# An audio tower on one core: the second attention layer as one stream of items, longer hand-overs between engines, and the exponent's bias made by ScalarE

## The chip, the cores and the metric

The kernel is written in Bass for one core of one Trainium2 chip. The metric is device time in microseconds of one execution. The engines are named as the profile names them: PE (TensorE, with PEld for its weight loads), DVE (VectorE), ACT (ScalarE), POOL (GpSimd) and SP (SyncE, here only a queue that issues DMAs). Each has its own instruction stream, runs it in order, and waits on semaphores; the kernel writes every wait itself.

## What is computed

Four sequences of 746 frames (padded to 750, six tiles of 125 rows each, 24 tiles in all), 128 channels, all in fp32:

```python
h = tdnn(x)                                        # 5-frame patches @ W, relu, batch norm
h = h + attention0(layernorm(h))                   # 8 heads, rope, causal mask with every third key left out
h = h + product_key_memory(layernorm(h))           # per row: 8 heads x top 8 of 128x128 keys,
                                                   # 64 gathered rows of two 16384x128 tables
h = h + attention1(layernorm(h))                   # conv over 3 frames, 8 heads, each query keeps its top 16 of 746 scores
h = h + experts(layernorm(h))                      # 8 experts, top-2 gates multiply the hidden layer, gelu
```

In attention1 each row of scores s becomes `exp(SCALE1*s - SCALE1*max)` for its sixteen largest scores and zero elsewhere; the negative bias `-SCALE1*max` is the column `negmax`.

## The kernel before

An **item** is one head of one tile of queries. Layer 0 has 192 items, layer 1 has 192; eight items make a tile, 48 a sequence. An item of layer 0 goes PE (scores) - DVE (mask and maximum) - ACT (exp) - PE (transposes) - ACT (`move`) - PE (values). An item of layer 1 goes PE (scores) - ACT (`copy_scores`) - DVE (`top16`: two times MAX8 and MATCH_REPLACE8, with the bias after the first maximum) - ACT (`exp_all`) - DVE (one product that keeps the sixteen) - PE - ACT - PE. After the eighth item a tile is **handed over**: ACT copies it out (`finish_copy`), PE turns it (`finish_turn`), DVE divides (`finish_divide`), PE turns back (`finish_back`), ACT moves it, PE projects (`finish_out`), DVE adds it to `h_tok` (`finish_add`).

The memory works in **groups**, one per tile of 125 rows, 24 in all. POOL gathers 64 rows per token in four chunks of 16 indirect DMAs into four ring buffers; DVE takes dot products of a chunk (`pk_dots`), ACT scales it (`pk_up`), PE sums its 16 pieces (`pk_sum`) and thereby frees the chunk's buffer (`ring_free`), DVE adds the sum (`pk_add`).

Everything is ordered by a global step number k, written out by hand. A group takes eight steps: its search for keys (`rank_piece`) eight, and its mixing (`mix_steps`) the ten from k = 8g+4 to 8g+13. Layer 0's items are spread over the steps up to k = 51, 3.3 a step (`ticks0`). Layer 1 follows by sequence: sequence b is projected (`project1`, all three projections in one step) at k = 8(6b+5)+13 and the next two, and its 54 ticks (48 items and 6 to drain) are spread over the 48 steps behind it (`ticks1`), so that every eighth step has two. The pipeline of items drains at the end of each sequence. The last sequence runs when the memory is done, by itself ("alone"): there the product that keeps the sixteen is replaced by a second exponential on ACT and a subtraction on POOL. Then the last tiles are prepared for the experts, all engines meet (`arrived`, `go_pe`, `go_act`), and the experts run: 6 groups of 500 tokens by 32 chunks of hidden units. Banks of PSUM are shared through semaphores: `take(bk)` makes PE wait until the bank is free; BANK_X and BANK_Y serve the rank search, the projections and the hand-overs of layer 1.

## Time and profile before

| | us |
|---|---|
| median of 3 runs | 3179.3 (3174.24 to 3180.58) |
| the profiled execution | 3174.37 |
| its span, first to last instruction | 3172.5 |

| engine | busy us | share of the span |
|---|---|---|
| PE | 2352.6 | 74% |
| DVE | 2116.8 | 67% |
| POOL | 1815.9 | 57% |
| ACT | 1531.4 | 48% |

The mean granted clock of PE is 0.848 of full speed. No engine is busy throughout; shares are means over stages that have different limits, so the stages have to be read one by one. Durations come from the one profiled execution; waits are named by the line that waits, and the line that it waited at in the same engine's queue ("PEq L383" is PE's own queue standing at line 383, which is the wait in `take`).

### The profile page before, as it was taken

How to read it: one execution, taken by the hardware profiler on the slowest of the kernel's cores; microseconds unless marked ns; L12 is line 12 of the kernel's file. 1: busy time of each engine (PE TensorE's matmuls, PEld its weight loads, DVE VectorE, ACT ScalarE, POOL GpSimd, SP SyncE). 2: the span in 40 equal slices, each digit the busy share in tenths (PEclk: the TensorE clock that was granted, in tenths of full speed). 3: DMA queues.
4: the chain of work that ended last, by engine and by line, in shares of the span. 5: the costliest groups of instructions: out<-in, count | busy, mean ns of one | idle time of the engine just before them, and what ended most of it. 6: DMA issues, size and time to landing. Idle time of an engine off the chain costs nothing. (4 is left out here: it accounts for less than half of the span.)

```text
span 3172.5 us, 46035 instructions
## 1 busy us (share of the span) xinstructions
PE 2352.6 (74%) x12128; PEld 1615.1 (51%) x12128; DVE 2116.8 (67%) x8119; ACT 1531.4 (48%) x3271; POOL 1815.9 (57%) x1780
## 2 busy tenths in 40 slices
PE   5688788878567767757776676667767777769998
PEld 3455555656455555545554554455555444534443
DVE  3445646454588788859778885887885555647776
ACT  2335454545345434534454454435544445536665
POOL 0244647466666666677667667766664122227776
PEclk7789988989689788867888886788888788879999
DMA  3122323233223333333333333323332100000000
GB/s 64 39 72 67 92 64 99 64 94 91 85 84 95 92 90 91 93 103 94 91 87 100 90 92 101 99 83 94 94 93 66 57 1 2 1 1 4 4 7 7
DMA packets 91892, 217.86 MB, mean 69 GB/s; under 512 B 37665, under 2 KB 40892, under 8 KB 91398
## 3 DMA queue, kind: packets, MB, share of 16 engines
q0 software_dynamic: 73728, 201.42, 22.1%
q1 hardware_dynamic: 17503, 13.49, 1.7%
q8 instruction: 102, 1.67, 0.2%
q14 instruction: 137, 1.11, 0.1%
q10 hardware_dynamic: 422, 0.16, 0.0%
HBM read 210.35 MB, written 1.53 MB: 67 GB/s over the span
## 5 line engine op out<-in xcount | busy, mean ns | idle before, releaser
L1643 POOL DMA_INDIRECT arena<-in_tables,idx x1536 | 1498.4, 976 | 929.5 <-POOLq L1640 468.4
L444 PE MATMUL psum<-att,v_b 125*17 125x125 f32 x3392 | 524.0, 310 | 46.2 <-PEq L440 40.8
L429 PE MATMUL psum<-ident,att 125*125 125x125 f32 x1696 | 313.3, 319 | 315.0 <-PEq L423 312.0
L889 ACT ACTIVATE arena<-arena,vals 125x128 f32<-125x128 f32 x1536 | 464.9, 390 | 34.7 <-ACTq L885 30.0
L429 PEld LDWEIGHTS psum<-ident,att 125*125 125x125 f32 x1696 | 262.9, 220 | 415.5 <-issue 404.9
L444 PEld LDWEIGHTS psum<-att,v_b 125*17 125x17 f32 x3392 | 341.6, 110 | 161.7 <-issue 69.6
L552 PE MATMUL psum<-arena,ident 125*125 125x128 f32 x3072 | 379.5, 284 | 4.1 <-PEq L550 3.9
L552 PEld LDWEIGHTS psum<-arena,ident 125*125 125x125 f32 x3072 | 364.9, 197 | 27.7 <-issue 26.1
L414 PE MATMUL psum<-QK,q_slot 128*125 128x512 f32 x384 | 250.0, 738 | 146.3 <-PEq L412 146.3
L794 ACT ACTIVATE att<-att,negmax 125x746 f32<-125x746 f32 x144 | 131.8, 916 | 465.6 <-ACTq L793 465.3
L1339 DVE CUSTOM_DVE_ANT_0 arena<-arena,xn 125x128 f32<-125x128 f32 x1536 | 340.1, 286 | 7.8 <-DVEq L1077 4.9
L1659 POOL TENSOR_TENSOR att<-att 128x500 f32<-128x500 f32 x192 | 238.7, 1246 | 132.7 <-POOLq L1658 132.1
L1115 DVE CUSTOM_DVE_ANT_0 att<-psum,stage 125x375 f32<-125x375 f32 (+3 forms) x192 | 100.9, 526 | 303.8 <-DVEq L1112 298.6
L1619 DVE TENSOR_TENSOR att<-psum,arena 128x1000 f32<-128x1000 f32 x192 | 230.3, 1200 | 103.8 <-DVEq L1618 103.7
L1068 ACT ACTIVATE att<-att,cols 128x1000 f32<-128x1000 f32 x192 | 215.6, 1129 | 102.2 <-ACTq L1067 102.2
L1653 POOL TENSOR_TENSOR att<-att,stage 125x746 f32<-125x746 f32 x48 | 78.6, 1637 | 285.9 <-POOLq L1651 285.9
L782 ACT ACTIVATE att<-att,negmax 125x375 f32<-125x375 f32 (+3 forms) x192 | 112.8, 588 | 264.1 <-ACTq L781 263.6
L1130 DVE MAX8 m<-att 125x8 f32<-125x746 f32 x144 | 134.6, 935 | 94.2 <-DVEq L1121 94.1
L737 PE MATMUL psum<-att,arena 128*128 128x500 f32 x384 | 192.9, 584 | 5.8 <-PEq L736 5.7
L722 PE MATMUL psum<-xT,arena 128*128 128x500 f32 x384 | 194.0, 588 | 0.8 <-PEq L716 0.8
L409 PE MATMUL psum<-QK,q_slot 128*125 128x375 f32 (+3 forms) x384 | 186.1, 571 | 0.0
L789 ACT COPY att<-psum 125x746 f32<-125x746 f32 x192 | 150.1, 782 | 57.5 <-ACTq L787 56.7
(173 smaller groups left out, 3315.2 us busy)
## 6 DMA issues: line engine op xcount, KB each, us to landing
arena<-in_tables,idx POOLq DMA_INDIRECT x1536
q_slot<-QK SPq DMA_DIRECT2D x384, 7.8 KB
arena<-in_W SPq DMA_DIRECT2D x2, 2048.0 KB, 10.3
arena<-in_x SPq DMA_DIRECT2D x5, 186.5 KB
stage<-in_mask SPq DMA_DIRECT2D x1, 793.5 KB
pkwq<-in_pkwq SPq DMA_DIRECT2D x1, 512.0 KB, 13.9
pkkeys<-in_pkkeys SPq DMA_DIRECT2D x1, 512.0 KB, 14.2
out<-h_tok SPq DMA_DIRECT2D x2, 250.0 KB
```

The costliest lines, as they stand in the source:

```text
L414: pe.matmul(bank[at_bank][0:ROWS, :], lhsT, KT[:, 0:512], start=True, stop=True)
L429: ins = pe.transpose(dst, pr[n % 3][:, ROWS * c:ROWS * (c + 1)], ident[0:ROWS, 0:ROWS])
L444: ins = pe.matmul(bank[BANK_O][row:row + VW, column:column + ROWS], v_b[:, par, h, c, :], pt[n % 2][:, ROWS * c:ROWS * (c + 1)], start=(c ...
L552: ins = pe.matmul(sum_bank, ident[0:ROWS, 0:ROWS], G[0:ROWS, c, r, C:2 * C], start=(c == 0 and r == 0), stop=(c == 3 and r == RING - 1))
L722: pe.matmul(bank[m % FF_RING][:, 0:GROUP], w1[:, m, :], xT[:, g * GROUP:(g + 1) * GROUP], start=True, stop=True).then_inc(z_ready, 1)
L737: pe.matmul(y_bank[g % 2][:, 0:GROUP], w2[:, m, :], g_sum[m % FF_RING], start=(m == 0), stop=(m == FCH - 1)).then_inc(chunk_done, 1)
L889: ins = act.activation(up, up, ACT.Copy, scale=vals[:, k:k + 1])
L1068: act.activation(zg[m % FF_RING], zg[m % FF_RING], ACT.Gelu, bias=col("b1", m)).then_inc(g_ready, 1)
L1339: ins = dve.tensor_tensor_reduce(down, down, xn2[:, g % 3, :], 1.0, 0.0, ALU.mult, ALU.add, xdot[:, k:k + 1])
L1619: dve.tensor_tensor(zg[m % FF_RING], bank[m % FF_RING][:, 0:GROUP].unsqueeze(1).to_broadcast([C, 2, GROUP]), gate[:, :, g * GROUP:(g + 1) ...
L1643: pool.indirect_dma_start(out=G[:, c, r, :], out_offset=None, in_=t["tables"], in_offset=bass.IndirectOffsetOnAxis(ap=idx[p][:, k:k + 1], ...
L1659: pool.tensor_tensor(g_sum[m % FF_RING], zg[m % FF_RING][:, 0, :], zg[m % FF_RING][:, 1, :], ALU.add).then_inc(gs_ready, 1)
```

## The change

1. **Layer 1 as one stream.** The 144 items of the first three sequences run one per step, from k = 57 to k = 200 (n = k - 57), with no drain between sequences; the alone items follow directly. A sequence is projected in four steps instead of two (turn, then one projection per step), early enough for its first item.
2. **Longer hand-overs.** The stages of a hand-over, which used to follow in consecutive ticks, are set by tables: in layer 0 the last stage lies 10 ticks behind a tile's last item and not 6, in layer 1 it lies 7 behind (8 in the alone part). In layer 1, DVE does its part behind the item of the step and ACT does its part behind `exp_all`, both ahead of it before. The projections of layer 0 are spread over 20 ticks and not 13.
3. **The end.** The last tile's hand-over, its norm, its router and its gates move into the first chunks of the experts (`last_piece`), on bank 7; the meeting of the engines is gone. ACT's loop over the six expert groups is written out. The gates of the earlier sequences are made in single halves.
4. **The bias.** In the first 144 items of layer 1 DVE no longer makes `negmax`; ACT does, from the maximum, ahead of `exp_all`.
5. **Small ones.** Mixing begins one step earlier (8g+3) and still ends with the tenth; layer 0 is spread over 56 steps and not 53; `pk_sum` of groups 0 to 6 adds two rows at a time (256 columns, two results that DVE adds); the gelu of the memory takes two instructions of DVE and not three; the experts' weights are loaded behind three more query loads.

```diff
-        C_STEPS = range(-1, 52)
+        C_STEPS = range(-1, 55)
+        QUICK = dict(copy=3, turn=3, divide=4, back=4, move=5, out=5, add=6, root=7, rooted=8)
+        EASY = dict(copy=3, turn=3, divide=5, back=6, move=8, out=8, add=10, root=12, rooted=13)
-            return [(g, k - 8 * g - 4) for g in range(NT) if 0 <= k - 8 * g - 4 <= 9]
+            return [(g, k - 8 * g - MIX_AT) for g in range(NT) if 0 <= k - 8 * g - MIX_AT <= MIX_LAST]
+        A1_AT = 57
+        ITEMS1, D_ITEMS = TILES * B, TILES * (B - 1)
+        K_END = A1_AT + D_ITEMS
+        EASY1 = dict(copy=3, turn=3, divide=4, back=5, move=6, out=6, add=7)
+        ALONE1 = dict(copy=3, turn=3, divide=5, back=5, move=7, out=6, add=8)
...
-                for r in range(RING):
-                    ins = pe.matmul(sum_bank, ident[0:ROWS, 0:ROWS], G[0:ROWS, c, r, C:2 * C],
-                                    start=(c == 0 and r == 0), stop=(c == 3 and r == RING - 1))
+                w = sum_width(g)
+                for r in range(0, RING, w):
+                    ins = pe.matmul(sum_bank[:, 0:C * w], ident[0:ROWS, 0:ROWS],
+                                    G[0:ROWS, c, r:r + w, C:2 * C] if w > 1 else G[0:ROWS, c, r, C:2 * C],
+                                    start=(c == 0 and r == 0), stop=(c == 3 and r + w == RING))
...
             def exp_all(n):
                 act.wait_ge(s_max, 1)
                 act.sem_inc(s_max, -1)
+                both(act.mul(negmax[:, n % 3:n % 3 + 1], m16[:, n % 2, 0:1], -SCALE1))
...
-                dve.tensor_scalar(negmax[:, n % 3:n % 3 + 1], top[:, 0:1], -SCALE1, None,
-                                  ALU.mult).then_inc(s_max, 1)
+                dve.sem_inc(s_max, 1)
...
             for k in range(K_FIRST, K_END):
-                b1 = max(0, (k - 55) // TILES)
...
+                early, n = ticks0(k), k - A1_AT
...
+                if n >= 0:
+                    exp_all(n)
+                    project_piece(k)
+                    between_items(n, BANK_Y, BANK_Y)
+                    if n >= 2:
+                        move(1, n - 2)
+                if n >= -1:
+                    copy_scores(n + 1)
...
-            settle(dve.drain())
-            dve.wait_ge(arrived, 2)
-            dve.sem_inc(arrived, -2)
-            dve.sem_inc(go_pe, 1)
-            dve.sem_inc(go_act, 1)
```

What this moves is seen best in the order of instructions. First PE where sequence 0's items end and sequence 1's begin, before: `att,v_b` are the last values of sequence 0, `arena,ident` sums of the memory, `ident,o_sb` / `ident,o_tok` / `a1w,oT` the hand-over of its last tile, and `stage` the next sequence's projection.

```order
L444 MATMUL psum<-att,v_b 17x125 x6
L552 MATMUL psum<-arena,ident 125x128 x32
L454 MATMUL psum<-ident,o_sb 125x128 x2
L461 MATMUL psum<-ident,o_tok 128x125
L391 MATMUL psum<-ident,stage 128x125 x6
L469 MATMUL psum<-a1w,oT 125x128
L470 MATMUL psum<-rows,ones_row 125x128
L496 MATMUL psum<-stage,a1w 128x375 x4
L503 MATMUL psum<-a1w,stage 125x128
L504 MATMUL psum<-rows,ones_row 125x128
```

The same place of PE in the changed kernel, with its own line numbers (`QK,q_slot` are scores of the next item, L464 transposes, L479 values, L533 a projection).

```order
L533 MATMUL psum<-stage,a1w 128x375 x2
L496 MATMUL psum<-ident,o_tok 128x125
L449 MATMUL psum<-QK,q_slot 125x512
L450 MATMUL psum<-QK,q_slot 125x234
L464 MATMUL psum<-ident,att 125x125 x6
L479 MATMUL psum<-att,v_b 17x125 x6
L596 MATMUL psum<-arena,ident 125x128 x16
L533 MATMUL psum<-stage,a1w 128x375 x2
L504 MATMUL psum<-a1w,oT 125x128
L505 MATMUL psum<-rows,ones_row 125x128
L555 MATMUL psum<-ident,xn 128x125
L449 MATMUL psum<-QK,q_slot 125x512
```

Scores, transposes and values of items now stand between the parts of the projection and of the hand-over, where before no item stood.

Then ACT at the end of the attention and the start of the experts, before (`std` is the root of the last norm, `lg` the router's exponential, `arena` the gates, L1068 the gelu of the experts in a loop).

```order
L766 ACT_TABLE_LOAD
L766 ACTIVATE std<-std 125x6
L772 COPY xT<-psum 128x500
L772 COPY xT<-psum 128x250
L983 ACT_TABLE_LOAD
L983 ACTIVATE lg<-lg 125x48
L997 COPY arena<-psum 128x500
```

The changed kernel's ACT from the experts' first chunk on (L1093 is the gelu, L804 the root, L1015 the router's exponential).

```order
L1093 ACT_TABLE_LOAD
L1093 ACTIVATE att<-att,cols 128x1000 x10
L868 COPY oT<-psum 128x125
L1093 ACTIVATE att<-att,cols 128x1000 x6
L804 ACT_TABLE_LOAD
L804 ACTIVATE std<-std 125x6
L1093 ACT_TABLE_LOAD
L1093 ACTIVATE att<-att,cols 128x1000 x7
L810 COPY xT<-psum 128x500
L1093 ACTIVATE att<-att,cols 128x1000 x4
L810 COPY xT<-psum 128x250
L1093 ACTIVATE att<-att,cols 128x1000 x7
```

The root and the router's exponential now stand between gelus, and the function tables are loaded once more for each change of function.

## Rows read from the trace of the kernel before

**Rows 1.** Windows by stage: length, busy us (instructions) per engine, PE clock, DMA share, GB/s.

```profile
148.00:803.00 655.00, 542.79 (x3093) 378.81 (x3092) 334.22 (x1892) 318.95 (x835) 375.86 (x393) 0.90 0.29 81
803.00:880.00 77.00, 40.20 (x172) 29.23 (x170) 36.94 (x208) 28.56 (x75) 40.88 (x42) 0.60 0.26 76
880.00:1346.00 466.00, 329.58 (x1969) 250.51 (x1970) 383.33 (x1553) 224.70 (x550) 317.90 (x324) 0.84 0.32 92
1346.00:1424.00 78.00, 44.36 (x232) 33.35 (x231) 42.07 (x231) 26.98 (x73) 59.41 (x61) 0.68 0.37 105
...
2428.00:2485.00 57.00, 37.21 (x201) 27.50 (x199) 16.93 (x73) 19.41 (x50) 0.38 (x1) 0.75 0.21 80
2485.00:2790.00 305.00, 220.71 (x1139) 147.18 (x1138) 198.26 (x386) 160.20 (x218) 76.83 (x47) 0.87 0.01 2
2790.00:2833.50 43.50, 21.03 (x92) 15.72 (x91) 6.94 (x41) 8.86 (x15) 1.76 (x1) 0.59 0.00 1
2833.50:3167.30 333.80, 327.00 (x790) 147.42 (x788) 236.70 (x203) 223.30 (x198) 238.74 (x192) 1.00 0.02 4
```

**Rows 2.** POOL's waits from 820 to 2430 us: us in total, times, longest.

```profile
POOL arena L1643 <- POOLq L1640: 176.3, 40, 18.6
```

**Rows 3.** POOL's timeline: first gather of groups 7, 10, 11 and 23.

```profile
887.26 1.07 POOL L1643 DMA_INDIRECT arena<-in_tables,idx  x1 [18.61 <-POOLq L1640]
...
1160.89 1.03 POOL L1643 DMA_INDIRECT arena<-in_tables,idx  x1 [5.75 <-POOLq L1640]
...
1252.33 0.94 POOL L1643 DMA_INDIRECT arena<-in_tables,idx  x1 [5.60 <-POOLq L1640]
...
2344.86 0.94 POOL L1643 DMA_INDIRECT arena<-in_tables,idx  x1 [7.05 <-POOLq L1640]
```

**Rows 4.** DVE's timeline: two items of layer 1 with no other work between.

```profile
956.29 0.93 DVE L1130 MAX8 m<-att 125x8 f32<-125x746 f32 x1
...
957.37 0.15 DVE L1134 TENSOR_SCALAR negmax<-m 125x1 f32<-125x1 f32 x1
...
961.76 0.93 DVE L1130 MAX8 m<-att 125x8 f32<-125x746 f32 x1
```

**Rows 5.** DVE's waits from 880 to 1346 us.

```profile
DVE m L1130 <- DVEq L1121: 32.4, 24, 20.4
DVE o_rec L1167 <- DVEq L1165: 16.2, 5, 8.6
DVE h_tok L1176 <- DVEq L1175: 16.1, 5, 6.4
```

**Rows 6.** PE's waits from 148 to 803 us.

```profile
PE psum L444 <- PEq L440: 35.0, 21, 4.1
...
PE psum L477 <- PEq L383: 17.9, 11, 2.4
PE psum L469 <- PEq L383: 14.6, 9, 4.8
```

**Rows 7.** PE's timeline: 16 sums of the memory; two chunks of the experts.

```profile
2420.57 4.69 PE L552 MATMUL psum<-arena,ident 125*125 125x128 f32 x32
...
2870.68 1.00 PE L737 MATMUL psum<-att,arena 128*128 128x500 f32 x2
...
2872.36 1.00 PE L737 MATMUL psum<-att,arena 128*128 128x500 f32 x2
```

**Rows 8.** DVE's waits from 2485 to 2790 us, the alone items.

```profile
DVE m L1156 <- DVEq L1121: 40.8, 17, 16.8
DVE h_tok L1176 <- DVEq L1175: 29.6, 5, 7.7
DVE o_rec L1167 <- DVEq L1165: 25.2, 5, 7.8
```

**Rows 9.** Timeline at the end: a table load, the experts' first product.

```profile
2806.02 1.28 ACT L766 ACT_TABLE_LOAD   x1 [4.96 <-ACTq L765]
...
2833.46 1.20 DVE L1619 TENSOR_TENSOR att<-psum,arena 128x1000 f32<-128x1000 f32 x1 [11.62 <-DVEq L1618]
```

More of the change, by code:

```diff
@@ new lines, in audio_tower, with at1 @@
+        EASY1 = dict(copy=3, turn=3, divide=4, back=5, move=6, out=6, add=7)
+        ALONE1 = dict(copy=3, turn=3, divide=5, back=5, move=7, out=6, add=8)
+        def at1(n, stage):
+            return [j for j in range(ITEMS1 // H)
+                    if n == H * j + H - 1 + (EASY1 if j < D_ITEMS // H - 1 else ALONE1)[stage]]
+        PREPARE = dict(stats=8, root=9, norm=10, turn=(11, 11), copy=(12, 12), logits=12, router=13, exp=14, top=15)
+        PREPARE2 = dict(stats=8, root=10, norm=11, turn=(15, 16), copy=(17, 18), logits=23, router=25, exp=27, top=28)
@@ L321, in audio_tower @@
+        CH = FCH
+        LAST = {"turn": 1, "divide": 6, "back": 5, "move": 9, "out": 8, "add": 13, "root": 15, "norm": 18,
+                "turn0": 17, "copy0": 22, "turn1": 21, "copy1": 26, "logits": 25, "router": 30, "exp": CH + 1,
+                "top": CH + 4, "gates0": CH + 5, "gated0": CH + 10, "gates1": CH + 10, "gated1": CH + 15,
+                "gates2": CH + 15, "gated2": CH + 20, "gates3": CH + 20, "gated3": CH + 25}
         block = ctx.enter_context(nc.Block())
@@ L393, in turn_part, with turn, scores @@
                 ins.then_inc(xT_here, 1)
-            def turn(xn, second=BANK_Y):
+            def turn(xn):
                 turn_part(xn, 0, BANK_X)
-                turn_part(xn, 1, second)
-            def scores(layer, s, n, alone=False):
+                turn_part(xn, 1, BANK_Y)
+            def scores(layer, s, n):
                 h, slot, par = n % H, s % Q_SLOTS, s // TPB % 2
@@ new lines, in gates @@
+            def gates(b, i, f, bk):
+                if (i, f) == (0, 0):
+                    pe.wait_ge(gates_ready, b + 1)
+                take(bk)
+                for j in (range(4), range(4, TPB))[f]:
+                    n = TPB * b + j
+                    ins = pe.matmul(bank[bk][:, ROWS * (j % 4):ROWS * (j % 4 + 1)],
+                                    p_i[:, i, n:n + 1].to_broadcast([ROWS, C]), ident[0:ROWS, 0:ROWS],
+                                    start=True, stop=True)
+                ins.then_inc(gate_here, 1)
@@ L709, in _ @@
-            turn(xn_3, BANK_X)
-            logits(B - 1)
-            pe.wait_ge(gates_ready, B)
-            for i in range(2):
-                gates(B - 1, i, BANK_X)
-            pe.drain().then_inc(arrived, 1)
-            pe.wait_ge(go_pe, 1)
-            pe.sem_inc(go_pe, -1)
+                if n >= -1:
+                    if n == -1:
+                        scores(1, slot1(0), 0)
+                    else:
+                        tick1(n)
+                if not early:
+                    sums_piece(k)
@@ L1020, in _ @@
[L1020 to L1031 removed]
+                project_first(k)
+                if n < 0:
+                    project_piece(k)
```

564 lines of the change are left out of this document (257 added, 307 removed).

## The prediction

> **What bounds the kernel now.** I read the windows by stage first [rows 1]. In the first long stage (148 to 803 us: attention of layer 0 beside the memory) PE is busy 83% of the time at a clock of 0.90, and nothing else passes 60%: PE sets the pace. From 880 us on (layer 1 beside the memory) no engine is above 82% (DVE), and yet all wait. Between these stages lie the drains: from 803 to 880 and from 1346 to 1424 us there is no item of layer 1, DVE is half idle, and the granted clock drops to 0.60 and 0.68. A third drain of the same length follows the second sequence of layer 1. At 2428 us the gathers end; 57 us pass until the alone items start, these take 305 us with no engine above 72%, then 43.5 us in which PE and ACT are mostly idle, then the experts, where PE is busy 98% at clock 1.0.
>
> The second view is POOL's waits. A gather takes 78 us / 61 = 1.28 us where POOL never waits [rows 1], so a group of 64 cannot take less than 81.8 us. The real pace: groups 10 and 11 start at 1160.89 and 1252.33 us, 91.4 us apart; groups 7 and 23 start at 887.26 and 2344.86, sixteen groups in 1457.6 us or 91.1 each [rows 3]. From 820 to 2430 us POOL waits 176.3 us in 40 pieces for a free ring buffer [rows 2]. So POOL is the nearest bound of the memory stage and is kept from it by what frees the buffers, which is the step rate of DVE, ACT and PE.
>
> The third view is what DVE waits for in 880 to 1346 us: 32.4 us for scores (up to 20.4 at a time), 16.2 for the turned tile, 16.1 for its projection [rows 5]. The last two are the hand-over: five tiles, 6.5 us a tile. The first is mostly one wait at the head of a sequence. In the alone stage the same three waits are 40.8, 25.2 and 29.6 us, 96 of 305 [rows 8].
>
> **The change, part by part.** I sum against the profiled execution (span 3172.5, 3174.4 in all); the median of the runs is 4.9 above it.
>
> *Layer 0 (148 to 803 us).* PE is the bound, so what leaves PE counts. Sixteen sums take 4.69 us in 32 passes, 147 ns a pass of 128 columns [rows 7]; a chunk of the experts has four passes of 500 columns in 1.68 us, so 0.84 ns a column, and 128 columns should take 107 ns: 40 ns a pass are fixed. Pairs of rows halve the passes: 16 x (215 + 40) ns = 4.1 us, 0.6 less a chunk, 2.4 a group, about 14 us over the six groups of this stage. The spread hand-overs touch PE's waits in `take` (17.9 in a projection, 14.6 in `finish_out`) [rows 6], 32.5 us; I take off two thirds, 24 us, as some will be found again in the next wait. The 35.0 us for the bank of the values [rows 6] stay: `finish_copy` is at the same tick. Sum -38, bounds 0 (every wait returns elsewhere) and -60 (all of it, at a higher clock).
>
> *From layer 0 to group 7.* Group 7 starts when the first chunk of group 6 is summed, at k = 55 before and at k = 54 now (mixing is a step earlier). The last item of layer 0 falls in k = 49 before and k = 50 now (3.25 ticks a step and not 3.32). So four steps lie between instead of six. They took 887.26 - 803 = 84 us, 14 each, with a projection in one piece; I take 45 us for four, as the projection mostly comes behind them: -39. Bounds 0 (they were one long chain anyhow) and -50.
>
> *Groups 7 to 23.* An item with nothing beside it takes 961.76 - 956.29 = 5.5 us of DVE [rows 4]. Eight steps had nine items, now eight: -5.5 a group. The bias leaves DVE: 0.15 us an instruction [rows 4], some 1.2 a group. The hand-over's waits go: up to 6.5. The group of 91 us would be at 78 us by DVE's chain, which is under POOL's 81.8. So POOL takes over as the bound. It won't be perfect: the first dot products of a group now stand in the same step as a half of the key search, so DVE's steps differ in length, and each sequence still pays its projection (norm, convolution, three projections through banks X and Y). I take 84.5 us a group, 2.7 over POOL's bound: 16 x 84.5 = 1352 against 1457.6, that is -106. Bounds: -145 (81.8 a group, less the margins) and -60 (87.3, DVE's chain keeps what it has and only drains go). The drains are inside this: the two that lie behind group 7, 78 us each, are the time in which POOL catches up, so nothing is counted for them apart.
>
> The bias itself: ACT gets a one-column instruction and a wait on itself ahead of `exp_all`, which I bound by a 0.3 us and nothing. The exponential is awaited only behind three more instructions of DVE of 0.93 us, and ACT is 48% busy. It costs nothing; without this cover it would be 144 x 0.3 = 43 us. The gelu and the double `pk_add` are fractions of a microsecond a group on an engine that then has slack.
>
> *From the last gather to the alone items.* Before, 57 us with a drain. Now the gathers end near k = 192 and eight more items have to pass, 5.5 us each plus the last group's mixing and the projection of the last sequence: 65 us, +8. Bounds -10 and +20.
>
> *Alone.* 305 us for 48 items, 6.35 each; PE is busy 220.7 us of it [rows 1], DVE 198. Of the 96 us of waits [rows 8] the hand-over's 54.8 should mostly go and the first 16.8 us belong to the start. PE's 220.7 us are the floor at this clock. I take 250 us, -55. Bounds -80 and -15.
>
> *End.* From the last DVE work to the experts' first product 43.5 us become the drain of two items, about 10: -33.
>
> *Experts.* PE is the bound, and the moved work of PE is added to it: the gates, router, turns and the last hand-over were most of its 21.0 busy us at a clock of 0.59 [rows 1], of which I put 12 on these; at full clock 7. DVE's and ACT's moved work is covered as long as it fits in the slack of the ring of four chunks: with 1.68 us a chunk and 1.2 us of DVE, the norm and the gates' arithmetic (2 to 3 us at a time) don't fit wholly. ACT gets changes of function: four more loads of 1.28 us [rows 9] between gelus, while five of the six at the heads of the loop go. I take +4 for these stalls, so +11. Bounds +4 and +25.
>
> For a change of function the Trainium skill ("ScalarE: Activation LUTs", section What ACT_TABLE_LOAD costs) has a second part: the engine drains as well, about 2.66 us for each switch in all. By that the four switches would hold ACT 10.6 us and not 5.1, and the experts would be some 3 us longer. It is the rule that speaks most against moving a root and an exponential between gelus, and the row alone shows only the load.
>
> Sum: -38 - 39 - 106 + 8 - 55 - 33 + 11 = -252. 3174.4 - 252 = 2922, and with 4.9 for the median **2927 us**, 7.9% faster.
>
> **Rivals.**
>
> *The chain stays the bound.* If the steps of layer 1 are not set by DVE's amount of work but by the way through ACT and PE, a step with one item takes as long as now on average: 466 us for 43 steps between the drains is 10.8, 86.7 us a group. Then groups 7 to 23 give 70 us, and the hand-overs would give about half in both other places (layer 0 -20, alone -25), the transition -20. With +8, -33 and +11: -149, 3030 us. For it: the largest of DVE's waits, 32.4 us for scores [rows 5], is a way through PE and ACT and no hand-over. Against: POOL's buffers are late by only 5.6 to 7.1 us at the heads of groups [rows 3], which is the 5.5 us of the item that goes. 20%.
>
> *All of it.* POOL's bound is met, layer 0 gives 60, the alone items run at PE's floor: -60 - 45 - 140 - 80 - 36 + 6 = -355, 2824 us. The granted clock speaks for it: it is lowest where PE stands idle [rows 1], and those stretches go. 12%. The Trainium skill says the same of the clock ("TensorE: Matmul & The Clock Gate", Part 1): throttled is the default and activity lifts it.
>
> *Slower: banks held across a step.* A hand-over in layer 1 holds BANK_Y from the turn to the divide, which now stands at the end of DVE's next step and not at its head; so do the way back and the projection. The rank search and the projections take the same bank, and PE runs in order: the next item's scores queue behind such a `take`. If each of the three holds cost DVE half a step (5 us), that is 15 us a tile, 18 tiles, 270 us, and the kernel would be at 3195 us. It decides from 14 us a tile. Against it: PE issues the next scores ahead of the hand-over in its step, so a hold of less than a step only delays transposes, and the rank search uses banks X and Y in other steps than those of the turn. 4%.
>
> **Chances.** The forecast (2860 to 2990) 62%, the chain 20%, all of it 12%, banks 4%, no change 2%. Differences under 0.2% can't be told from none here. The range reaches to the first two rivals: 2845 to 3035. Faster 0.95, same 0.01, slower 0.04.
>
> **What would show it.** Right: sixteen groups from group 7 in about 1350 us; POOL's waits for buffers behind 820 us down from 176 to about 50; no stretch without items of layer 1, DVE's waits for turned tiles near zero; PE's clock not below 0.8 in the memory stage; the alone items in 250 us; 10 us between the last item and the experts, and these at about 345 us. Wrong: a pace of 87 us a group with POOL waiting, or long waits of PE at `take` in the steps of a hand-over.

## The result, and the profile after

| | before | after |
|---|---|---|
| median of 4 runs, us | 3176.77 (3173.75 to 3180.58) | 3039.17 (3032.05 to 3039.6) |
| ratio, 95% interval | 1 | 0.9561 (0.9542 to 0.958) |
| profiled execution, us | 3174.37 | 3038.77 |

The kernel is 4.4% faster, not 7.9%. The time lies 4 us outside the range that was given, and only about half of the forecast gain of 252 us is there. The page of the changed kernel: engines, then the busy tenths in 40 slices of 76 us each.

```profile
PE 2342.4 (77%) x11680; PEld 1602.9 (53%) x11680; DVE 2093.1 (69%) x7934; ACT 1557.4 (51%) x3412; POOL 1859.9 (61%) x1780
...
PE   4677787787867677776777777777766788889999
...
POOL 0253546456767777777777777777777023346776
PEclk7788888797977888888778787878887899899999
```

From slice 13 to slice 31 POOL shows the same seven tenths. That layer 1 has no drains any more is seen in DVE's items, from one first maximum to the one eight items later: over the two changes of sequence eight items took 144 and 143 us before and take 97 and 94 now, elsewhere 75 to 91 before and 78 to 87 now. The windows by stage answer to [rows 1]. The columns are again length, busy us (instructions) of PE, PEld, DVE, ACT and POOL, clock, DMA share and GB/s.

```profile
148.00:856.00 708.00, 570.15 (x2763) 385.87 (x2761) 335.92 (x1914) 328.86 (x862) 386.89 (x404) 0.87 0.27 77
856.00:902.00 46.00, 23.60 (x103) 17.17 (x101) 35.65 (x209) 21.58 (x60) 30.14 (x31) 0.67 0.32 91
902.00:2266.00 1364.00, 1007.06 (x5820) 760.51 (x5819) 1112.81 (x4637) 696.73 (x1792) 1047.98 (x1025) 0.81 0.35 100
...
2349.00:2434.00 85.00, 59.12 (x290) 42.07 (x291) 53.82 (x126) 39.57 (x82) 0.26 (x1) 0.78 0.02 5
2434.00:2677.00 243.00, 202.59 (x1194) 145.99 (x1194) 199.72 (x390) 163.82 (x222) 76.82 (x47) 0.93 0.05 19
2677.00:2684.00 7.00, 5.09 (x40) 3.81 (x39) 0.28 (x2) 2.39 (x4) 1.76 (x1) 1.00 0.00 0
2684.00:3031.00 347.00, 334.41 (x837) 153.41 (x835) 246.16 (x241) 225.05 (x206) 238.21 (x192) 0.99 0.02 4
```

Set beside the terms of the sum, with the same marks in both traces (the first scores of item 24 and of item 191 for layer 0, first gathers for groups):

| stretch | before | after | moved | forecast |
|---|---|---|---|---|
| layer 0, item 24 to item 191 | 655 | 708 | **+53** | -38 |
| item 191 to group 7 | 84 | 46 | -38 | -39 |
| groups 7 to 23 (16) | 1457.6 | 1363.9 | -94 | -106 |
| last gather to first alone item | 57 | 86 | +29 | +8 |
| alone items, first to last maximum | 300 | 238 | -62 | -55 |
| last item to the experts' start | 48 | 12 | -36 | -33 |
| experts, first to last product | 327.0 | 340.6 | +13.6 | +11 |

They add up to -134, and the spans differ by 135.5. Five of the seven steps came within 12 us of their number. One has the wrong sign and is 91 us off: layer 0.

### The profile page after: what moved, and what is told of

It reads as the page before. It is cut to its first block and busy times, and to the rows that moved or that the text cites. A ratio compares the mean times of both kernels' runs of the same rounds, so it can differ in the third digit from the quotient of the medians.

```text
span 3037.0 us, 45320 instructions
## 1 busy us (share of the span) xinstructions
PE 2342.4 (77%) x11680; PEld 1602.9 (53%) x11680; DVE 2093.1 (69%) x7934; ACT 1557.4 (51%) x3412; POOL 1859.9 (61%) x1780
## 5 line engine op out<-in xcount | busy, mean ns | idle before, releaser
L1642 POOL DMA_INDIRECT arena<-in_tables,idx x1536 | 1542.9, 1004 | 805.9 <-issue 452.5
L479 PE MATMUL psum<-att,v_b 125*17 125x125 f32 x3392 | 535.8, 314 | 50.7 <-PEq L475 50.7
L464 PE MATMUL psum<-ident,att 125*125 125x125 f32 x1696 | 320.3, 325 | 281.6 <-PEq L458 279.7
L464 PEld LDWEIGHTS psum<-ident,att 125*125 125x125 f32 x1696 | 276.2, 227 | 369.9 <-issue 357.9
L479 PEld LDWEIGHTS psum<-att,v_b 125*17 125x17 f32 x3392 | 347.6, 112 | 171.7 <-issue 77.8
L1364 DVE CUSTOM_DVE_ANT_0 arena<-arena,xn 125x128 f32<-125x128 f32 x1536 | 338.1, 285 | 83.1 <-DMA arena<-in_tables,idx 79.7
L596 PE MATMUL psum<-arena,ident 125*125 125x128 f32 (+1 forms) x2624 | 388.2, 308 | 4.4 <-PEq L593 4.4
L596 PEld LDWEIGHTS psum<-arena,ident 125*125 125x125 f32 x2624 | 350.7, 200 | 46.2 <-issue 28.5
L1093 ACT ACTIVATE att<-att,cols 128x1000 f32<-128x1000 f32 x192 | 215.9, 1129 | 116.3 <-ACTq L1092 116.0
L832 ACT ACTIVATE negmax<-m 125x1 f32<-125x1 f32 x144 | 28.7, 199 | 423.7 <-ACTq L831 423.3
```

Source lines behind the costliest of these rows:

```text
L464: ins = pe.transpose(dst, pr[n % 3][:, ROWS * c:ROWS * (c + 1)], ident[0:ROWS, 0:ROWS])
L479: ins = pe.matmul(bank[BANK_O][row:row + VW, column:column + ROWS], v_b[:, par, h, c, :], pt[n % 2][:, ROWS * c:ROWS * (c + 1)], start=(c ...
L596: ins = pe.matmul(sum_bank[:, 0:C * w], ident[0:ROWS, 0:ROWS], G[0:ROWS, c, r:r + w, C:2 * C] if w > 1 else G[0:ROWS, c, r, C:2 * C], star ...
L1093: act.activation(zg[m % FF_RING], zg[m % FF_RING], ACT.Gelu, bias=col("b1", m)).then_inc(g_ready, 1)
L1364: ins = dve.tensor_tensor_reduce(down, down, xn2[:, g % 3, :], 1.0, 0.0, ALU.mult, ALU.add, xdot[:, k:k + 1])
L1642: pool.indirect_dma_start(out=G[:, c, r, :], out_offset=None, in_=t["tables"], in_offset=bass.IndirectOffsetOnAxis(ap=idx[p][:, k:k + 1], ...
```

## The experiments

A kernel with layer 0's tables as before is called A in what follows; several variants start from it. Ratios are to the kernel before and stand with their 95% interval; times are medians of 4 runs.

### Layer 0

**A: layer 0's tables as before.** The hand-over's stages, the projections' times and parts return to what they were; all else is the changed kernel.

```diff
-        EASY = dict(copy=3, turn=3, divide=5, back=6, move=8, out=8, add=10, root=12, rooted=13)
-        TICKS0 = ITEMS0 + EASY["rooted"]
+        EASY = QUICK
+        TICKS0 = ITEMS0 + 13
...
-        PROJECT0 = {24: 1, 64: 2, 112: 3}
-        PARTS = (6, 8, 11, 12, 14, 16, 19, 20)
-        PROJECT0_VALUES = 22
+        PROJECT0 = {26: 1, 74: 2, 122: 3}
+        PARTS = (4, 5, 6, 7, 8, 9, 10, 11)
+        PROJECT0_VALUES = 12
...
-                    for b in projecting0(n, 3 + f):
+                    for b in projecting0(n, 2 + f):
...
-                    for b in projecting0(n, 4 + f):
+                    for b in projecting0(n, 3 + f):
```

> The changed kernel with layer 0's hand-over and layer 0's projections as in the kernel before (projections start at items 26, 74 and 122 and take 13 ticks; the last stage of a hand-over 6 ticks behind a tile), everything else as changed. In the changed kernel the stretch from item 24 to item 191 of layer 0 takes 708 us against 655 before. Theory 1 (the two tables of layer 0 cost the time: bank F held longer, the projection of sequence 1 finished too late): the stretch is back at about 655 us and the kernel at 2985. Theory 2 (the cost comes from elsewhere, from mixing a step earlier or the paired sums): the stretch stays above 695 and the kernel at 3030 or more.

Measured: 2997.17 us, 0.943 (0.94 to 0.9461), so 42 us less than the changed kernel. The stretch of layer 0 is 673 us and not 708; everything behind it is the same (group 7 comes 46 us behind item 191, a group takes 85.31 us). Other kernels below with the same layer 0 had it at 664 to 670.

**Only the hand-over back.** The first four lines of A's edit.

```diff
-        EASY = dict(copy=3, turn=3, divide=5, back=6, move=8, out=8, add=10, root=12, rooted=13)
-        TICKS0 = ITEMS0 + EASY["rooted"]
+        EASY = QUICK
+        TICKS0 = ITEMS0 + 13
```

> The changed kernel with only layer 0's hand-over as before (last stage 6 ticks behind a tile), the projections of layer 0 spread as changed. If the longer hold of bank F by the hand-over costs the time, the stretch from item 24 to 191 falls from 708 to about 675 us and the kernel to 3005. If the spread projections do it (late end at tick 46, two ticks ahead of the first item that needs them, and a part in every second tick), it stays at 695 to 708 and the kernel at 3025 to 3040.

Measured: 3013.51 us, 0.9489 (0.9457 to 0.9521); stretch 687. Undone in this order, the longer hand-over therefore costs 26 us of time and the spread projections another 16; the projections alone were not put back. Each of the two was meant to take PE's waits away. PE's waits in the stretch show what came of that: first the changed kernel, answering to [rows 6] (L512 is the projection, L504 `finish_out`, L479 and L464 the values and the transposes of items, L521 the projection of values, L418 is in `take`).

```profile
PE psum L479 <- PEq L475: 44.6, 18, 6.2
PE psum L512 <- PEq L418: 41.9, 18, 5.5
PE psum L464 <- PEq L458: 31.0, 29, 4.3
PE psum L521 <- PEq L418: 9.0, 3, 4.3
```

Then A, over its 673 us.

```profile
PE psum L464 <- PEq L458: 33.2, 30, 3.9
PE psum L479 <- PEq L475: 33.0, 17, 4.3
PE psum L512 <- PEq L418: 20.4, 11, 5.1
PE psum L504 <- PEq L418: 14.1, 10, 3.4
```

The hand-over's own wait, 14.6 us before and 14.1 in A, is indeed gone in the changed kernel. But the projections wait 41.9 us for their bank in place of 17.9 (20.4 in A, and 26.3 with only the hand-over back), the values' projection 9.0, and the items' values 44.6 in place of 35.0: the two streams that now last longer share the banks and meet in `take`. All of PE's time that isn't busy went from 655 - 542.8 = 112 to 708 - 570.2 = 138 us, +26, and PE's busy time grew by 27 us. A tells what of this belongs to the two tables:

```profile
147.00:820.00 673.00, 560.76 (x2767) 379.22 (x2767) 336.87 (x1915) 328.11 (x861) 386.28 (x403) 0.89 0.29 81
```

Here PE is idle for 112 us, as before the change, and busy for 561. So the tables cost 26 us of idle time and 9 of busy time, the latter with a clock that goes from 0.89 in A to 0.87. The other 18 us of busy time are in A too, at a clock of 0.89 against 0.90, which makes some 6 of them (542.8 x 0.90 / 0.89 = 549).

**The first projection earlier.** Tile by tile (eight items each), the changed kernel loses most in the last tile of sequence 0, from item 40 to the first of sequence 1 (47 us in place of 29), and in the tile of sequence 2 in which the projection of sequence 3 begins, from item 112 (51 in place of 29; with only the hand-over back 44, in A 32). In the latter PE also makes two chunks of the memory's sums, 6.2 us each (in A 3.7 each), where before the change one of 3.8 us fell in it, so only a part of its loss over the 29 us is the projection. Here only the spread projection of sequence 1 starts eight items earlier.

```diff
-        PROJECT0 = {24: 1, 64: 2, 112: 3}
+        PROJECT0 = {16: 1, 64: 2, 112: 3}
```

> The changed kernel with the projection of sequence 1 in layer 0 eight ticks earlier (from item 16 and not 24). DVE waits 15.3 us for the scores of item 48 in the changed kernel, and the queries' loads end only there. If that wait is the late projection, tile 5 goes from 46.6 us back to about 31 and the kernel is 12 to 15 us faster (3025). If the time is lost again in the ticks 16 to 24, or the load was not what was late, no change (3039).

Measured: 3026.24 us, 0.9526 (0.9493 to 0.9559): 13 less, stretch 697, and the tile from item 40 takes 33 us and not 47, of which its neighbour gives 6 back. The reason is seen in PE's timeline of the changed kernel. Columns: start, duration, engine, line, operation, and the idle time before it.

```profile
247.97 1.10 PE L444 MATMUL psum<-QK,q_slot 128*125 128x500 f32 x2
253.32 0.76 PE L521 MATMUL psum<-a0w,stage 128*125 128x128 f32 x2 [4.25 <-PEq L418]
...
259.02 5.31 PE L596 MATMUL psum<-arena,ident 125*125 125x256 f32 x16
264.18 0.60 PE L464 MATMUL psum<-ident,att 125*125 125x125 f32 x4
```

The last parts of the projection, spread over 20 ticks, now fall on the last items of sequence 0: 4.3 us of wait for the bank, 5.7 us of products, 5.3 us of sums, and no item in the 15 us between. Sequence 1's first scores come behind them, at 265.7 us. Started earlier, the same work lies between items that are there.

**Sums of one row.** A, with all of `pk_sum` as before.

```diff
-            return 2 if g <= TPB else 1
+            return 1
```

> The kernel with layer 0's tables as before (2997 us), and the memory's sums of groups 0 to 6 made one row at a time again, as before. The prediction had 2.4 us a group for the pairs. The trace of the changed kernel speaks against it: 16 rows take 3.66 us one by one and 3.62 in pairs at full clock. If pairs save nothing, no change (within 6 us). If the pairs are worse (sums of 6.2 to 6.6 us are seen with them at the low clock), some of the 18 us that the stretch from item 24 to 191 still has over before (673 and 655) comes back: 2985 to 2992. If the prediction's term holds, 2997 + 12.

Measured: 2994.39 us, 0.9415 (0.9369 to 0.946), against A's 2997.17: no difference, where the forecast had 14 us. The durations say why. First the kernel before, then the changed one, at a place where both run undisturbed.

```profile
367.15 3.66 PE L552 MATMUL psum<-arena,ident 125*125 125x128 f32 x32
```

```profile
362.20 3.62 PE L596 MATMUL psum<-arena,ident 125*125 125x256 f32 x16
```

Thirty-two passes of 128 columns take as long as sixteen of 256, within 0.04 us: 0.89 ns a column, and nothing like 40 ns fixed to a pass. Over both of these the granted clock is 1.00. Over the 4.69 us of [rows 7] it is 0.79, and 3.66 / 0.79 = 4.63; over the 5.31 us in pairs above it is 0.69, and 3.62 / 0.69 = 5.25. So these were the same chunks at a lower clock.

**Fewer steps for layer 0.** A, with layer 0 over 53 steps as before and its ticks cut with them.

```diff
-        C_STEPS = range(-1, 55)
+        C_STEPS = range(-1, 52)
...
-        TICKS0 = ITEMS0 + 13
+        TICKS0 = ITEMS0 + 8
```

> The kernel with layer 0's tables as before (2997 us), and layer 0 spread over 53 steps as before instead of 56 (3.32 ticks a step). If the remaining 10 to 18 us of layer 0's stretch come from three more steps of memory work among the same items, the stretch falls to 655 to 660 us, but the item 191 then lies a step earlier in the memory's work and group 7 does not start sooner: 2990 to 3000 in all. If the spread has no part in it, stretch and total stay.

Measured: 3008.54 us, 0.9478 (0.9443 to 0.9514), 11 more than A; the stretch is 670, as in A, and group 7 starts at 874 and not 866. Fewer steps alone give layer 0 nothing that can be told, and group 7 comes 56 us behind item 191 and not 46.

### Layer 1 beside the memory

**The bias back on DVE.**

```diff
-                both(act.mul(negmax[:, n % 3:n % 3 + 1], m16[:, n % 2, 0:1], -SCALE1))
...
-                dve.sem_inc(s_max, 1)
+                dve.tensor_scalar(negmax[:, n % 3:n % 3 + 1], top[:, 0:1], -SCALE1, None,
+                                  ALU.mult).then_inc(s_max, 1)
```

> The changed kernel with the bias of the exponential made by DVE as before. Theory of the prediction: POOL's gathers bound this stage and DVE has slack, so nothing changes (3039, within 6 us). Rival: DVE's chain still counts, then 144 times 0.15 to 0.25 us on DVE make it 20 to 35 us slower. Second rival: the gathers themselves are slowed by what DVE does beside them, then a small loss of up to 5 us.

Measured: 3037.53 us, 0.9562 (0.9532 to 0.9592), and 85.09 us a group in place of 85.25. The fourth part of the change is worth nothing that can be told. On ACT the instruction takes 0.20 us, as the line's own row says (durations are lowest, median and highest in ns).

```profile
L832 ACT ACTIVATE negmax<-m x144: 185/203/204, 920.2 to 2425.6; 125x1 f32<-125x1 f32 x144
```

**What bounds a group now.** The first gathers of groups 7 and 23 in the changed kernel, answering to [rows 3], and POOL's waits from 900 to 2350 us, answering to [rows 2].

```profile
902.01 0.95 POOL L1642 DMA_INDIRECT arena<-in_tables,idx  x1 [6.73 <-POOLq L1639]
...
2265.94 0.95 POOL L1642 DMA_INDIRECT arena<-in_tables,idx  x1 [0.30 <-issue]
```

```profile
POOL arena L1642 <- issue: 318.7, 1044, 1.0
POOL arena L1642 <- POOLq L1639: 21.4, 38, 6.7
```

POOL waits 21.4 us for buffers where it waited 176.3. It issues almost without a break, 1364 us for 1024 gathers, 1.33 us each: POOL is the bound, as forecast, but a gather costs more than the 1.28 us of the forecast: 1.023 us in the mean and 0.30 us between two. Its median is the same; its longest is not (lowest, median, highest in ns; 1635 was the highest before).

```profile
L1642 POOL DMA_INDIRECT arena<-in_tables,idx x1536: 940/946/2653, 130.0 to 2348.3; - x192
```

A few microseconds of the changed kernel's timeline show which gathers are long.

```profile
1133.41 1.28 DVE L1315 TENSOR_TENSOR onehot<-onehot,i8f 125x512 f32<-125x512 f32 x2
1133.71 2.65 POOL L1642 DMA_INDIRECT arena<-in_tables,idx  x1 [0.30 <-issue]
...
1134.61 0.93 DVE L1175 SCALAR_TENSOR_TENSOR att<-att 125x746 f32<-125x746 f32 x1
...
1136.67 0.94 POOL L1642 DMA_INDIRECT arena<-in_tables,idx  x1 [0.30 <-issue]
```

The gather that lies beside two of DVE's lines with two tensors read from SBUF (L1315 and L1175) lasts 2.65 us and not 0.94. Over the sixteen groups, each gather sorted by what DVE does for more than 0.1 us of its first 0.945 us, the means are these (number of gathers in brackets):

| beside the gather | before | after |
|---|---|---|
| two tensors, `onehot` (L1281 and L1290, now L1306 and L1315) | 1.10 (45) | 1.69 (46) |
| two tensors, the product that keeps the sixteen (L1150, now L1175) | 1.07 (160) | 1.21 (136) |
| two tensors of 128 columns, the memory's dot products (L1339, now L1364) | 0.97 (197) | 0.98 (257) |
| none of these | 0.95 (622) | 0.95 (585) |

Sixteen of the gathers, one a group, last over 2.6 us, and before the change none did: in every group the product now comes right behind the two operations of L1315, as above, where before it came more than 7 us behind them. That alone is 1.7 us a group.

**Without that product.** A, and in the 144 items beside the memory the product of two tensors (L1175) is replaced by a third MATCH_REPLACE8, which reads one tensor and eight columns. This leaves out the selection of the sixteen: the weights of those items are other ones. It is to show whether it is the two inputs that stretch the gathers.

```diff
-                dve.scalar_tensor_tensor(p_n, w_n, NEG, p_n, ALU.is_equal, ALU.mult).then_inc(p_ready, 1)
+                dve.match_replace(p_n, top[:, 8:16], p_n, NEG).then_inc(p_ready, 1)
```

> The kernel with layer 0's tables as before (2997 us), in which the product that keeps the sixteen scores is left out in the first 144 items of layer 1; in its place stands a MATCH_REPLACE8 of about the same length on the exponentials, which reads one tensor and not two (so what is computed there is not the selection). Sixteen groups take 85.3 us each now, and gathers that run beside the product take up to 1.68 us, others 0.95. If DVE instructions that read two tensors slow the gathers, and the gathers are the bound, the pace falls by 3 to 5 us a group, to 81 or 82, and the kernel by 50 to 70 us, to 2930 to 2945. If the pace is set by anything else, it stays at 85.3.

Measured: 2961.21 us, 0.9317 (0.9274 to 0.9361), 36 less than A; 83.25 us a group in place of 85.31, and 81 to 83 in the groups away from a change of sequence, around the 81.8 of the forecast. The mean gather in 900 to 2260 us is 0.973 us, against 1.028 in A and 0.981 in the kernel before. The longest one:

```profile
L1642 POOL DMA_INDIRECT arena<-in_tables,idx x1536: 940/946/1812, 128.5 to 2271.4; - x192
```

So the product stretches the gathers: where it was, they take 0.96 us in the mean and not 1.23, and those beside `onehot` 1.39 and not 1.68. With the change POOL's bound moved up by 3.5 us a group. It isn't that more gathers had the product beside them: they were fewer (136 for 160), and each was stretched more. One cause of that is seen above, the product right behind L1315; the rest is not taken apart. The Trainium skill ("GPSIMD Engine Reference", section 1, Specifications) says that GpSimd shares its SBUF interfaces with VectorE, with contention when an instruction of DVE has two SBUF inputs. The traces agree: 1.69, 1.21 and 0.98 us beside such instructions, 0.95 us beside the rest.

**Half of the gathers.** A, but from group 8 on POOL gathers every second row only; the other rows of a buffer are those of before, so the memory's sums are others. It takes POOL's bound away and shows the engines' own pace.

```diff
-                dve.wait_ge(gathered[c], g * 256 + 256)
+                dve.wait_ge(gathered[c], g * 256 + 256 if g < 8 else 2048 + (g - 7) * 128)
...
-            with pool.Fori(0, NT // 2):
+            with pool.Fori(0, 4):
...
+            with pool.Fori(0, NT // 2 - 4):
+                for p in range(2):
...
+                        for r in range(0, RING, 2):
```

> The kernel with layer 0's tables as before, in which from group 8 on only every second row of a chunk is gathered (half of the gathers are left out, the others' buffers keep old rows). This takes POOL away as a bound and shows the pace of DVE, ACT and PE by themselves. The prediction has 78 us a group for that chain against 81.8 for POOL. If POOL is the only bound at 85.3, the pace goes to 75 to 80; if the chain of the engines is as near, it stays at 84 to 85.

Measured (one run): 2920.44 us. A group is here eight of DVE's items, counted from the third item of a tile to the third of the next. Ordinary groups take 77 to 79 us, the 78 that the forecast had for DVE's chain. But at the two changes of sequence behind group 8 a group takes 97 us, in A 96 and in the changed kernel 98 at the first of these places. Here are, in the kernel with half of the gathers, such an ordinary group, the one at the change of sequence, and an ordinary one later.

```profile
1204.00:1282.00 78.00, 61.20 (x360) 46.55 (x358) 67.78 (x281) 41.91 (x110) 31.67 (x32) 0.78 0.19 55
1282.00:1378.00 96.00, 69.02 (x397) 51.94 (x396) 75.12 (x308) 48.73 (x120) 30.99 (x32) 0.80 0.16 47
1544.00:1621.00 77.00, 58.68 (x366) 44.88 (x365) 67.72 (x284) 42.00 (x110) 30.96 (x32) 0.86 0.20 56
```

The group at the change costs 18 us more: 7.3 of it is DVE's work (norm and projection), 10.7 is DVE's idle time, most of it waiting for scores, while PE waits for banks in turn. That is what "each sequence still pays its projection" comes to. The next two take 81 and 84 us, so none of it is made up here, and the engines' own mean over the first 128 items is 1304 / 16 = 81.5 us and not 78. POOL doesn't feel these places in A: the first gathers of its groups from 7 to 23 lie 84.1 to 86.0 us apart throughout.

**Mixing a step later.** A, with mixing from 8g+4 and layer 1 one step later.

```diff
-        MIX_AT, MIX_LAST = 3, 9
+        MIX_AT, MIX_LAST = 4, 9
...
-        A1_AT = 57
+        A1_AT = 58
```

> The kernel with layer 0's tables as before (2997 us), and the memory's mixing one step later again (8g+4), with layer 1's stream one step later too so that their positions to each other stay. If the earlier mixing is what keeps layer 0's stretch at 673 us and not 655, the stretch falls to about 655 and the kernel to about 2985. Otherwise the stretch stays and one step more costs 5 to 10 us: 3002 to 3007.

Measured: 2993.37 us, 0.942 (0.9375 to 0.9465); 84.22 us a group in place of 85.31, which is 17 us over the sixteen, of which the later start of group 7 takes back 7. In time it can't be told from A. But the mean gather of groups 7 to 23 is 0.99 us here and not 1.03, with the same work in DVE's queue: 1.14 us beside the product, 1.09 beside `onehot`, and no gather over 2.6 us, as the product comes 9 us behind L1315. And groups away from a change of sequence take 82 to 84 us, those at one 85 to 88. So what the gathers lose depends on which of DVE's instructions stand beside them, and with fewer stretched gathers the changes of sequence are felt again.

**The short hand-over in layer 1.** A, with the hand-over's stages in consecutive ticks.

```diff
-        EASY1 = dict(copy=3, turn=3, divide=4, back=5, move=6, out=6, add=7)
+        EASY1 = dict(copy=3, turn=3, divide=4, back=4, move=5, out=5, add=6)
```

> The kernel with layer 0's tables as before (2997 us), with the hand-over of the first 144 items of layer 1 in consecutive ticks as before (divide 4, back 4, move 5, out 5, add 6). Theory: with one item a step the chain of the engines has 78 us a group where POOL needs 85, so a shorter hand-over is covered: no change, 85.3 us a group. Rival: the hand-over's waits (6.5 us a tile before) come back on top, 87 to 90 us a group, 30 to 70 us.

Measured: 2998.46 us, 0.9443 (0.9409 to 0.9477), 85.31 us a group as in A. Beside the memory the length of the hand-over is worth nothing that can be told.

### The alone items

The forecast put their gain on the hand-over's waits (54.8 us, [rows 8]). Two things in the change could have taken these waits away: the longer hand-over, and the hand-over's place behind the item's own work on DVE and ACT. The first kernel makes it short again.

```diff
-        ALONE1 = dict(copy=3, turn=3, divide=5, back=5, move=7, out=6, add=8)
+        ALONE1 = dict(copy=3, turn=3, divide=4, back=4, move=5, out=5, add=6)
```

> The kernel with layer 0's tables as before (2997 us), with the hand-over of the alone items in consecutive ticks as before (divide 4, back 4, move 5, out 5, add 6). The 48 alone items take 238 us now and 300 before, measured from the first MAX8 to the last. If the longer hand-over is what gave the 62 us, they go back to 280 to 300 and the kernel to 3035 to 3055. If the place behind the item (DVE's part after top16, ACT's after the exponentials) is what gave them, or the missing drain, they stay near 240 and the kernel at 2997 to 3005.

Measured: 2997.64 us, 0.9452 (0.9415 to 0.9489); the alone items take 240 us against A's 238. The next kernels move the place. First a control: short, with ACT's copies of gates a tick earlier, which the others need.

```diff
-                    for b, i, f in gating(n - 2):
+                    for b, i, f in gating(n - 1):
```

> The kernel with layer 0's tables as before and the alone items' hand-over in consecutive ticks (2997 us), with ACT's copies of the gates one tick earlier. A control for the next two, which need it: alone items in 240 us, total unchanged.

Measured: 2999.62 us, 0.9438 (0.9407 to 0.9469), alone 240. Then DVE's divide and add ahead of the item's search for its maxima, as before the change.

```diff
             def item_end(n, bk):
+                if n < D_ITEMS:
+                    item_fin(n, bk)
...
+                item_fin(n, BANK_X)
```

> As o7_control, with DVE's divide and add of the alone items' hand-over ahead of the item's first MAX8 as in the kernel before. If DVE waits there for PE, which is one to two items behind, and this wait cost the 60 us, the alone items go from 240 to 285 or more and the kernel to 3040 or more. If the place is nothing: 240.

Measured: 3031.8 us, 0.9539 (0.951 to 0.9568), alone 268. Then ACT's stages ahead of the exponentials too.

```diff
             def between_items(n, fin, second):
+                if n < D_ITEMS:
+                    fin_items(n, fin)
...
+                if n < ITEMS1:
+                    fin_items(n, BANK_X)
```

> As o6_dve_ahead, with ACT's copies of the hand-over ahead of the exponentials too, which is the order before. If the order within a tick explains all: 295 to 305 us for the alone items, 3055 in all. If DVE's part alone explained it: as o6_dve_ahead.

Measured: 3044.98 us, 0.9595 (0.956 to 0.9629), alone 284. And last both ahead, with the long hand-over (its edit is against the kernel with both ahead).

```diff
-        ALONE1 = dict(copy=3, turn=3, divide=4, back=4, move=5, out=5, add=6)
+        ALONE1 = dict(copy=3, turn=3, divide=5, back=5, move=7, out=6, add=8)
-                    for b, i, f in gating(n - 1):
+                    for b, i, f in gating(n - 2):
```

> The kernel with layer 0's tables as before (2997 us), both parts ahead as in o5_both_ahead, but with the longer hand-over (divide 5, move 7, add 8). If a tick more between PE's turn and DVE's divide does the same as the place behind the item, the alone items stay at 240 to 250; if only the place helps, they take as long as in o5_both_ahead.

Measured: 3009.48 us, 0.9474 (0.9447 to 0.95), alone 251. The four together, length of the alone stretch in us:

| | hand-over ahead of the item's work | behind it |
|---|---|---|
| short | 284 | 240 |
| long | 251 | 238 |

Either half of the change takes the waits away; the place does it by itself (-44), the length by itself nearly (-33), and the second of them adds little. DVE's waits in the alone stretch of the kernel with both ahead and short are those of [rows 8] again (28.1 and 23.3 us for 25.2 and 29.6):

```profile
DVE o_rec L1198 <- DVEq L1196: 28.1, 6, 5.7
DVE h_tok L1207 <- DVEq L1206: 23.3, 6, 5.7
DVE m L1187 <- DVEq L1153: 14.1, 18, 4.6
```

and of the control, short but behind, where only the scores are still waited for:

```profile
DVE m L1181 <- DVEq L1147: 19.3, 23, 4.6
```

### The best version

A, with sums of one row, layer 0 over 53 steps, mixing from 8g+4 and layer 1 from step 58.

> A candidate for the best version: layer 0's tables, layer 0's 53 steps, the mixing one step later with layer 1's stream one step later (58) and the sums row by row as in the kernel before; layer 1's stream, its hand-overs, the bias and the end as changed. The single edits gave 2993 to 2997 against 3039. If their small parts add: 2980 to 2990; if all are within the noise of each other, 2990 to 2997.

Measured: 2985.46 us (2979.5 to 2990.47), 0.9405 (0.9368 to 0.9441): 1.8% under the changed kernel. Against A it is 12 us, and the two intervals overlap. Its windows, the same stretches as above:

```profile
147.00:804.00 657.00, 550.20 (x3097) 384.15 (x3094) 332.32 (x1884) 319.13 (x835) 373.97 (x389) 0.89 0.28 80
804.00:866.00 62.00, 30.53 (x162) 25.79 (x162) 38.80 (x231) 30.94 (x89) 43.23 (x46) 0.64 0.34 96
866.00:2216.00 1350.00, 1000.08 (x5868) 768.57 (x5869) 1116.35 (x4636) 694.76 (x1789) 1013.91 (x1025) 0.80 0.36 101
```

Layer 0 takes 656 us here, as before the change; 16 us of the 52 won come back as the gap to group 7 (62 us in place of 46).

## Why the prediction was wrong, and where it was right

**Layer 0 is the step that failed.** "*Layer 0 (148 to 803 us)*" took 14 us off for the paired sums and 24 for the waits in `take`, and gave 0 and -60 as bounds; it was +53, 91 us away. (The 24 is said to be two thirds of 32.5 us, which would be 22.) The forecast treated waits as something that a looser schedule can only take away, and its upper bound for the stretch was no change at all. The 14 for the sums are nothing, since a chunk read at a lower clock was taken for one at the full clock: the fixed 40 ns of a pass don't exist. The 24 for the waits didn't come either: the waits of the projections and of `finish_out` went from 32.5 to 43.0 us (41.9 and 1.1), and others came beside them. Of the 53 us on top, the hand-over table costs 20 us of the stretch (708 to 687, 26 of the whole time) and the spread projections 14 (687 to 673, 16 of the whole time). Starting the projection of sequence 1 earlier takes 11 of the stretch back by itself, so the edge between two sequences is a good part of it.

What keeps A at 673 and not at 655 is PE's busy time, 561 us for 543, and not its waits, which are 112 us in both. What this busy time is was not taken apart. One row at a time, the steps and the mixing don't take it away each alone (667, 670, 667, where kernels with A's own layer 0 lie at 664 to 673), while all three together give 656. Why they have to go together stays open.

**From layer 0 to group 7** was right (46 us, 45 foretold), for the reason given.

**Groups 7 to 23** were right in mechanism and nearly in size: 85.25 us a group for 84.5. POOL became the bound. DVE's chain is at 78 in ordinary groups, as it was worked out, and at 81.5 with the changes of sequence. The size of POOL's bound was off: a gather was priced in a drain, where DVE had less to do beside it, and beside the items it takes 1.33 us and not 1.28, so that the floor of this kernel is 85 and not 81.8. That the number fits is luck: the 2.7 us of margin were meant for uneven steps and for projections, which POOL's pace doesn't show, and the stretched gathers filled them.

**Last gather to the alone items** is the second step that missed, by 21 us, and lies past its own upper bound of +20. In the window of 85 us DVE waits 11.0 us for the last gathers to land and 8.7 for the last group's sum; the estimate of eight items at 5.5 us had neither. No run tried this part.

**Alone** gave 62 us for 55, from the hand-over's waits that were named. That the longer hand-over is what removes them was half of it: the place in the queue does it alone. Two readings were off. The wait of 16.8 us ends with the first of the alone items, so it lies in the 57 us before them and not in the 305. And PE's 220.7 busy us were no floor: in the 238 us PE is busy for 198, at a clock of 0.94 in place of 0.87.

**End and experts** came as worked out. The moved work cost 13.6 us for 11. For the four changes of function the row of the profile gave only the load, 1.28 us, and the rule of the Trainium skill added a drain to it. The timeline of the changed kernel's ACT at the moved root decides that:

```profile
2716.63 2.23 ACT L1093 ACTIVATE att<-att,cols 128x1000 f32<-128x1000 f32 x2 [2.83 <-ACTq L1092]
2718.88 1.28 ACT L804 ACT_TABLE_LOAD   x1
2720.18 0.21 ACT L804 ACTIVATE std<-std 125x6 f32<-125x6 f32 x1
2720.40 1.28 ACT L1093 ACT_TABLE_LOAD   x1
2721.70 3.17 ACT L1093 ACTIVATE att<-att,cols 128x1000 f32<-128x1000 f32 x3
```

From the end of one gelu (2718.86) to the start of the next (2721.70) there are 2.84 us for two loads and the root. The Trainium skill ("ScalarE: Activation LUTs", What ACT_TABLE_LOAD costs) has 2.66 us in all for each switch; an estimate by it is 5.3 us for the two. The measurement goes by the load alone.

**The rivals.** The result stands at 3039 us, next to the 3030 of "the chain stays the bound", and its cause is another: groups go at 85.25 us and not 86.7, POOL's waits are 21 us, and what is missing was lost in layer 0. "All of it" was met in the alone part only. "Banks held across a step" was looked for in layer 1, where the pace shows none of it; but its mechanism, a wider hand-over whose banks PE's next `take` runs into, is what happened in layer 0, at 41.9 us of waits in the projections (26.3 with the short hand-over), where the forecast had not priced it.

## What to carry to other kernels

Where one engine bounds a stage, spreading the side work in its queue is no free move: stages that lie further apart hold a bank longer between them, meet other holders, and the last of them may land where there is no longer any main work to hide it; price such a move with a loss as one end. What has to wait is better put behind the step's own work in the same queue than made longer: moving it there won 44 us where stretching it won 33, and both together 46. And a duration for a price is to be taken at the clock and beside the neighbours that it will have: two of this forecast's rows (the sum at 4.69 us, the gather at 1.28 us) were true where they were read and not where they were used.

## What the runs showed of the hardware that was not expected

An indirect gather of 0.94 us lasts up to 2.65 us when DVE works on two tensors from SBUF beside it; over a stage the mean went from 0.981 to 1.023 us, and to 0.973 without the largest such product, and one gather a group lasts over 2.6 us only where two such operations of DVE follow each other closely (none does with the mixing a step later, mean 0.99 us). In layer 0 the two tables brought 26 us of PE's idle time and a clock of 0.87 in place of A's 0.89, with 9 us more of busy time; that the one causes the other was not tested by itself. On PE 32 passes of 128 columns and 16 of 256 cost the same (3.66 and 3.62 us, both at a clock of 1.00). Two loads of a function's table and the root between two gelus took 2.84 us, 1.28 us a load.
